# Slots of a three-layer interaction network dealt in another order, and low passes up to two slots late

**Profiler page.** The page is one execution under the profiler, slowest core; times in us unless marked ns, Lnnn a source line. Parts: engine busy times, 40 slices in busy tenths (PEclk is TensorE's granted clock), DMA queues, the critical chain, the costliest instruction groups (busy, mean ns, idle before and its releaser), DMA issues.

```text
span 2519.9 us, 34423 instructions
## 1 busy us (share of the span) xinstructions
PE 2280.7 (91%) x8256; PEld 1536.7 (61%) x8256; DVE 2020.1 (80%) x1222; ACT 1479.6 (59%) x1670; POOL 2127.8 (84%) x900
## 2 busy tenths in 40 slices
PE   2899999999999999999999999999999999999998
PEld 1566666666666666666666666666666666666665
DVE  3687888888878878878888888788788788888886
ACT  2556656656556566566566565565665665665655
POOL 1688888888888888888888888888888888888888
PEclk9999999999999999999999999999999999999999
DMA  8998888887887888887888888878878888888780
GB/s 196 224 209 202 187 201 192 190 199 188 190 203 184 189 195 191 192 206 180 202 193 188 204 179 194 203 187 188 204 179 195 200 186 200 189 193 198 188 181 17
DMA packets 100919, 477.84 MB, mean 190 GB/s; under 512 B 35288, under 2 KB 37822, under 8 KB 52456
## 3 DMA queue, kind: packets, MB, share of 16 engines
q1 hardware_dynamic: 98496, 475.99, 81.3%
q10 hardware_dynamic: 2408, 1.68, 0.2%
HBM read 475.50 MB, written 15.91 MB: 195 GB/s over the span
## 4 chain that ended last, share of the span: by engine, by line
DVE 36%; PE 19%; issue 18%; ACT 16%; POOL 10%; DVEq 1%; DMA 1%; ACTq 0%; POOLq 0%
DVE z L591 26%; ACT z_h L473 12%; POOL z_l L601 10%; PE acc L380 8%; DVE z_l L601 6%; PE acc L387 6%; PE acc L401 5%; DVE z_psum L591 3%; ACT h L478 3%; DMA x_bc<-w_rows 1%; ACT direct L482 0%; DVEq L565 0%; ACTq L471 0%; DVEq L595 0%; ACTq L534 0%
## 5 line engine op out<-in xcount | busy, mean ns | idle before, releaser
L601 POOL TENSOR_TENSOR z_l<-z,z_h 128x1024 fp32r<-128x1024 f32 (+1 forms) x896 | 2127.6, 2401 | 387.7 <-ACT z_h L473 379.9
L591 DVE TENSOR_TENSOR z<-x_bc,h 128x2048 f32<-128x2048 f32 x576 | 1308.6, 2281 | 332.0 <-PE acc L401 181.9
L473 ACT ACTIVATE z_h<-z 128x1024 fp32r<-128x1024 f32 (+1 forms) x896 | 920.7, 1055 | 895.9 <-DVE z L591 894.3
L387 PE MATMUL acc<-z_h,w_h 128*128 128x512 f32 (+1 forms) x2240 | 901.6, 403 | 234.5 <-ACT z_h L473 231.7
L387 PE MATMUL acc<-z_h,w_l 128*128 128x512 f32 (+1 forms) x2240 | 887.6, 396 | 0.0
L401 PE MATMUL acc<-z_l,w_h 128*128 128x512 f32 (+1 forms) x2240 | 840.1, 454 | 1.3 <-POOL z_l L601 1.3
L380 PE MATMUL acc<-z,w_f 128*128 128x512 f32 (+1 forms) x1536 | 722.1, 592 | 0.0
L387 PEld LDWEIGHTS acc<-z_h,w_h 128*128 128x128 f32 (+1 forms) x2240 | 422.0, 188 | 387.0 <-ACT z_h L473 253.5
L401 PEld LDWEIGHTS acc<-z_l,w_h 128*128 128x128 f32 (+1 forms) x2240 | 412.3, 189 | 277.8 <-POOL z_l L601 115.7
L387 PEld LDWEIGHTS acc<-z_h,w_l 128*128 128x128 f32 (+1 forms) x2240 | 422.5, 189 | 95.8
L380 PEld LDWEIGHTS acc<-z,w_f 128*128 128x128 f32 (+1 forms) x1536 | 290.5, 189 | 218.9 <-issue 184.5
(11 more groups left out here) (13 smaller groups left out, 52.1 us busy)
## 6 DMA issues: line engine op xcount, KB each, us to landing
x_bc<-x_halves SPq DMA_DIRECT2D x640, 512.0 KB, 12.8
x_g<-x_pairs SPq DMA_DIRECT2D x64, 1638.0 KB
x_f<-x_pairs SPq DMA_DIRECT2D x64, 234.0 KB
x_pairs<-in_x_t SPq DMA_DIRECT2D x64, 78.0 KB
x_halves<-in_x_t SPq DMA_DIRECT2D x64, 40.0 KB
x_pairs<-in_x_t SPq DMA_DIRECT2D x64, 40.0 KB
x_halves<-in_x_t SPq DMA_DIRECT2D x64, 38.0 KB
out_y<-y_sum SPq DMA_DIRECT2D x128, 16.0 KB, 13.5
```

Of the source, the lines that this page charges most:

```text
L387: m = nc.tensor.matmul(a[:, :], part[s.layer][0:k, w, :], z_h[0:k, slot, j, :], start=t == 0 and part is w_h, stop=False)
L473: nc.scalar.activation(z_h[0:r, slot, 0:n, :], z_of(s)[0:r, 0:n, :], ACT.Copy).then_inc(zh_made, 1)
L591: nc.vector.tensor_tensor(out, in0, in1, ALU.mult).then_inc(z_made, len(mine))
L601: engine.tensor_tensor(z_l[0:r, lo, 0:n, :], z_of(s)[0:r, 0:n, :], z_h[0:r, hi, 0:n, :], ALU.subtract).then_inc(done, 1)
```

**Starting point.**

| | before |
|---|---|
| median of 3 runs (lowest to highest) | 2522.59 us (2521.82 to 2525.02) |
| the profiled execution, its span | 2521.68 us, 2519.9 us |
| TensorE busy, share of the span | 2280.7 us, 91% |
| GpSimd busy | 2127.8 us, 84% |
| VectorE busy | 2020.1 us, 80% |
| ScalarE busy | 1479.6 us, 59% |
| mean granted TensorE clock | 0.996 |

**Computes.**

```python
x = r_x                                  # (2048, 39, 16)
h = x
for W, b in ((W0, b0), (W1, b1), (W2, b2)):
    z = einsum('bfd,bgd->bfgd', x, h)    # h has 39 fields, then 64
    cur = relu(einsum('bfgd,fgl->bld', z, W) + b)      # l = 128
    h, direct = cur[:, :64], cur[:, 64:] # the last layer: direct = cur
    outs.append(direct)
y = concatenate(outs, axis=1).sum(-1)    # (2048, 256)
```

**Patch.** The kinds of slots are dealt anew. In a period there were 14 P, 4 V and 6 F slots (28, 7 and 12 tiles); there are now 14 P, 5 V and 5 F slots (28, 10 and 9 tiles). More products are of one slot: 17 products a period where there were 14, and 12 of them go to the three places of z where 10 did. The first part of layer 2 has 14 tiles and the second 6, where they had 12 and 8. Places of z, z_h and z_l are dealt by one function, `turns`. A split slot's third pass on TensorE, which ran behind the high passes of the next slot, now runs up to two slots late, and is caught up at each F slot. The ReLUs and the sum stand at other distances from their layers.

```diff
-L1_PRODUCTS = [("P", "P"), ("P", "F"), ("V",), ("P", "P"), ("P", "F"), ("V",)]
-L0_PRODUCTS = [("V",), ("P", "F"), ("V",)]
-L2A_PRODUCTS = [("P", "P"), ("F", "P"), ("P", "F")]
-L2B_PRODUCTS = [("P", "F"), ("P", "P")]
-
-FIRST_PLACES = [1, 2, 0, 1, 2, 0, 1, 2, 1]
-MID_PLACES = [0, 1, 2, 0, 1, 2, 0, 1, 2, 1]
-LAST_PLACES = [0, 1, 2, 0, 1, 2, 0, 1, 2, 0, 1]
+
+L1_PRODUCTS = [("V",), ("P",), ("P",), ("P", "P"), ("V",), ("F", "P"), ("P", "F")]
+L0_PRODUCTS = [("V",), ("P",), ("P", "F")]
+L2A_PRODUCTS = [("P",), ("V",), ("P", "F"), ("P",), ("F", "P")]
+L2B_PRODUCTS = [("V",), ("P", "P")]
+PLACES = 3
 ZH_RING = 6
 ZL_RING = 4
 GROUP = 4
 NGROUP = T1 // GROUP
-NA = 3
+NA_TILES = 2 * sum(len(kinds) for kinds in L2A_PRODUCTS)
+NA = NA_TILES // GROUP
+
+RELU_L1 = 4
+RELU_L2 = 5
+RELU_L0 = 6
+X_F_AT = 8
+SUM_AFTER = 8
+
+LATE = 2
...
-def slots_of(parts, places):
-
-    out, at = [], iter(places)
-    n = 0
+    high: Any
+    low: Any
+
+
+def turns(total, ring):
+
+
+    rest = total % ring
+    return iter([n % ring for n in range(total - rest)] + [(ring - rest + 1) // 2 + n for n in range(rest)])
+
+
+def slots_of(parts):
+
+
+    kinds = [kind for part in parts for product in part[3] for kind in product]
+    at = turns(len([product for part in parts for product in part[3] if product != ("V",)]), PLACES)
+    high, low = (turns(len([kind for kind in kinds if kind != "F"]), ring) for ring in (ZH_RING, ZL_RING))
+    out, n = [], 0
     for layer, ahead, tile, products in parts:
-        for kinds in products:
-            place = None if kinds == ("V",) else next(at)
-            for j, kind in enumerate(kinds):
+        for product in products:
+            place = None if product == ("V",) else next(at)
+            for j, kind in enumerate(product):
                 tiles = tuple(t for t in (tile, tile + 1) if t < (T0 if layer == 0 else T1))
-                out.append(Slot(layer, ahead, kind, tiles, n, j, place))
+                split = kind != "F"
+                out.append(Slot(layer, ahead, kind, tiles, n, j, place, next(high) if split else None, next(low) if split else None))
                 tile += len(tiles)
             n += 1
     return out
 
 
-NA_TILES = NA * GROUP
-FIRST = slots_of([(0, 0, 0, L0_PRODUCTS), (1, 0, 0, L1_PRODUCTS), (0, 1, 0, L0_PRODUCTS), (2, 0, 0, L2A_PRODUCTS)], FIRST_PLACES)
-MID = slots_of([(1, 0, 0, L1_PRODUCTS), (2, -1, NA_TILES, L2B_PRODUCTS), (0, 1, 0, L0_PRODUCTS), (2, 0, 0, L2A_PRODUCTS)], MID_PLACES)
-LAST = slots_of([(1, 0, 0, L1_PRODUCTS), (2, -1, NA_TILES, L2B_PRODUCTS), (2, 0, 0, L2A_PRODUCTS), (2, 0, NA_TILES, L2B_PRODUCTS)], LAST_PLACES)
-PER = len(MID)
-assert len(FIRST) == len(LAST) == PER
+FIRST = slots_of([(0, 0, 0, L0_PRODUCTS), (1, 0, 0, L1_PRODUCTS), (0, 1, 0, L0_PRODUCTS), (2, 0, 0, L2A_PRODUCTS)])
+MID = slots_of([(1, 0, 0, L1_PRODUCTS), (2, -1, NA_TILES, L2B_PRODUCTS), (0, 1, 0, L0_PRODUCTS), (2, 0, 0, L2A_PRODUCTS)])
+LAST = slots_of([(1, 0, 0, L1_PRODUCTS), (2, -1, NA_TILES, L2B_PRODUCTS), (2, 0, 0, L2A_PRODUCTS), (2, 0, NA_TILES, L2B_PRODUCTS)])
...
+def earlier(p, pos, same):
+
+    s = p.slots[pos]
+    before = [(p, at) for at in range(pos - 1, -1, -1)]
+    q = p.before()
+    while q is not None:
+        before += [(q, at) for at in range(len(q.slots) - 1, -1, -1)]
+        for found in before:
+            if same(found[0].slots[found[1]], s, found[0] is p):
+                return found
+        before, q = [], q.before() if p.known else None
+    return next((found for found in before if same(found[0].slots[found[1]], s, True)), None)
+
+
+def high_earlier(p, pos):
+
+    return earlier(p, pos, lambda o, s, here: o.high == s.high)
+
+
+def low_earlier(p, pos):
+
+    return earlier(p, pos, lambda o, s, here: o.low == s.low)
...
+    return earlier(p, pos, lambda o, s, here: o.place == s.place and o.nth == s.nth and not (here and o.product == s.product))
...
         def pe_period(pe, p):
-            late = None
+            late = []
+
+            def same(q, pos):
+                return (p.slots[q].layer, p.slots[q].ahead) == (p.slots[pos].layer, p.slots[pos].ahead)
+
+            def all_begun(q, pos):
+                return any(same(n, q) and T1 - 1 - (T1 - T0) * (p.slots[n].layer == 0) in p.slots[n].tiles for n in range(pos + 1))
+
+            def catch_up(n, pos):
+
+                while len([q for q in late if p.slots[q].kind != "F"]) > n:
+                    q = late.pop(0)
+                    done = 1
+                    while late and p.slots[late[0]].kind == "F":
+                        late.pop(0)
+                        done += 1
+                    pe_low(pe, p, q, done, all_begun(q, pos) and not any(same(n, q) for n in late))
+
             for pos, s in enumerate(p.slots):
                 if p.known and p.v == 0:
-                    if s.layer < 2 and s.tiles[0] == 0 and late is not None:
-                        pe_low(pe, p, late, 1)
-                        late = None
+                    if s.layer < 2 and s.tiles[0] == 0:
+                        catch_up(0, pos - 1)
                     if s.layer == 1 and s.tiles[0] == 0:
                         pe.wait_ge(w_high, 2)
                         pe.wait_ge(w_low, 2)
@@ -417,19 +446,13 @@
                         pe.wait_ge(w_high, 3)
                         pe.wait_ge(w_low, 3)
                         pe.wait_ge(w_f_loaded[2], 16 * len(runs(WHOLE_TILES[2])))
-                m = pe_high(pe, p, pos)
-                if s.kind == "F":
-                    if late is None:
-                        m.then_inc(contracted, 1)
-                    else:
-                        pe_low(pe, p, late, 2)
-                        late = None
+                m = pe_high(pe, p, pos, s.kind == "F" and not late and all_begun(pos, pos))
+                if s.kind == "F" and not late:
+                    m.then_inc(contracted, 1)
                 else:
-                    if late is not None:
-                        pe_low(pe, p, late, 1)
-                    late = pos
-            if late is not None:
-                pe_low(pe, p, late, 1)
+                    late.append(pos)
+                catch_up(0 if s.kind == "F" else LATE, pos)
+            catch_up(0, len(p.slots) - 1)
...
+            end = {(l, a): last_of(p, l, a) for l, a in {(s.layer, s.ahead) for s in p.slots}}
             for pos, s in enumerate(p.slots):
                 act_round(act, p, pos)
-                if first:
-                    if pos == 3:
-                        act_split_w(act, 1)
-                        act.wait_ge(bias_loaded, 48)
-                        act_relu_l0(act, p, 0)
-                    if pos == 8:
-                        act_split_w(act, 2)
-                        act_copy_x_f(act, 1)
-                    if pos == 14:
-                        act_relu_l1(act, p)
-                    if pos == 21:
-                        act_relu_l0(act, p, 1)
-                elif last:
-                    if pos == 12:
-                        act_relu_l1(act, p)
-                    if pos == 16:
-                        act_relu_l2(act, p, -1, acc[1])
-                else:
-                    if pos == 8:
-                        act_copy_x_f(act, p.v + 1)
-                    if pos == 13:
-                        act_relu_l1(act, p)
-                    if pos == 17:
-                        act_relu_l2(act, p, -1, acc[1])
-                    if pos == 21:
-                        act_relu_l0(act, p, 1)
+                if first and pos == end[0, 0]:
+                    act_split_w(act, 1)
+                    act.wait_ge(bias_loaded, 48)
+                    act_relu_l0(act, p, 0)
+                if first and pos == end[0, 0] + 5:
+                    act_split_w(act, 2)
+                    act_copy_x_f(act, 1)
+                if not first and not last and pos == X_F_AT:
+                    act_copy_x_f(act, p.v + 1)
+                if pos == min(end[1, 0] + RELU_L1, min(n for n, s in enumerate(p.slots) if s.layer == 2 and s.ahead == 0) - 1):
+                    act_relu_l1(act, p)
+                if (2, -1) in end and pos == end[2, -1] + RELU_L2:
+                    act_relu_l2(act, p, -1, acc[1])
+                if (0, 1) in end and pos == end[0, 1] + RELU_L0:
+                    act_relu_l0(act, p, 1)
...
+            end = {(l, a): last_of(p, l, a) for l, a in {(s.layer, s.ahead) for s in p.slots}}
             for pos, s in enumerate(p.slots):
-                if s.product == product:
-                    continue
-                product = s.product
-                if s.kind == "V" and low is not None:
-                    low_part(dve, nc.vector, zl_dve, p, low)
-                    low = None
-                dve_product(dve, p, pos)
-                if low is not None:
-                    low_part(dve, nc.vector, zl_dve, p, low)
-                    low = None
-                if s.kind == "V":
-                    low = pos
-                if first and pos == 3:
```

(57 more changed lines are left out.)

**After the run.** The kernel now needs 7.2% less time.

The changed kernel takes 2344.45 us (median of four runs, 2322.4 to 2353.6) against 2522.2 us (2519.17 to 2525.02) for the kernel before: a ratio of 0.928 with a 95% interval of 0.922 to 0.935, so it is faster by 7.2%. The profiled execution took 2322.4 us, its span is 2320.6 us. It was the fastest of the four, 22 us under their median; what follows on waits and periods was measured in it.

A forecast was written before the change was run, and what follows sets the result against it. TensorE was taken to bound the block at 34.8 us; about 0.9 us of waiting made 35.7, so 2.67 x 63 = 168 us less, 2354 us. Range 2308 to 2435 us, 8 times in 10; chance of faster 0.91.

The forecast's parts named there:

- The places of z cause the waits of 2.17 us for GpSimd and 2.88 us for TensorE, and both nearly go: At the seam to layer 1, place 1 is retaken early and VectorE stands; 2.17 and 2.88 us should nearly go.
- 12 products in four full turns: Per block, 12 products take the three z places in turn, so each place comes back only after two other products.
- The wait of 1.81 us for ScalarE: VectorE's wait for ScalarE, 1.81 us in each block, listed among the waits that begin at VectorE.
- Shorter products at the heads of layers shorten each restart: Layers begin with a product of two tiles, half as long as the 2.28 us one, shortening each restart.
- Work moves: Three tiles a block go from whole to split: TensorE 35.3 to 34.8 us, VectorE 31.6 to about 33.4, GpSimd 33.0.
- TensorE sets a floor of 34.8 us and 0.9 us of waiting is added, 35.7: Per block, TensorE's work bounds at 34.8 us; three engines within 2 us of each other leave about 0.9 us waiting.
- The way to the other side: At five V slots VectorE waits for ScalarE, GpSimd starves: 0.5 us a block more, 2554 us; chance of slower 0.06.

**Why the prediction was right, and where it was not.**

**What made the kernel faster.** Mainly VectorE's shorter waits: 6.91 us of idle time in a period of 38.36 us became 1.63 in 35.04, against 1.96 us more work. How little each wait stands alone was seen from both sides. On the old order, moving the quick return of z's places away from the seam between layers 2 and 1 gave 96 us (2426.5 against 2522), moving layer 1's ReLU behind the rounding of the next V slot 77 us (2445.1), and both together no more than the first (2429.3). On the new order, putting that ReLU ahead of the V slot again took 88 us back (2432.5), and a long product at the head of layer 1 took 67 (2412.0). So half of the 178 us is shown to come from waits that one-line edits of the old kernel take away. The other 85 belong to the new order as a whole and are not divided. A part of them may be TensorE's smaller work: by the durations in the trace of the kernel before it is about 0.5 us a period, and with it put back the changed kernel's 34.81 would come to 35.3, more than its period of 35.04 (an estimate). In the old order with both cures TensorE was busy 35.96 of 36.84 us. No run put that work back into the new order. The new distances of layer 2's and layer 0's ReLU and of the sum, and the 14 and 6 tiles of layer 2, were not tried alone either.

**The places of z cause the waits of 2.17 us for GpSimd and 2.88 us for TensorE, and both nearly go: right for the kernel before, incomplete for the new one.** The waits are 0.49 and none after the change. But the reason given, 12 products in four full turns, didn't prove to be what protects the new order: with the regular turn broken again in the changed kernel it took 2333 us, no more than with it (2344, 2322 to 2354). Products of one slot stand there where a place comes back early. They need only half a place, which would explain it; the run with the long head, where a product of two slots waits for its second half, agrees.

**The wait of 1.81 us for ScalarE: named, and given no cause or price. This was the step that was missing.** It was three ReLU operations (2.0 us) queued ahead of a z_h that VectorE needed at once. Moved away alone in the old order it is worth 1.23 us a period, nearly as much as the places (1.52); brought back in the new order it costs 1.71.

**Shorter products at the heads of layers shorten each restart: given no price of its own, and right only in part.** A long head of layer 1 costs 1.39 us a period (36.43 against 35.04). The wait at the head grows from 0.37 to 1.21 us, for the second half of a place; the wait for z_h behind it grows from 0.49 to 0.96 us, for the rounding of two slots instead of one. Only the second is the length of the product by itself.

**Work moves: right.** TensorE was forecast at 34.8 us a period and measured 34.81. That it came so near is partly luck: it started from 35.51 and not 35.3 and fell by 0.70 and not 0.5, and its busy time varies for the same work (35.49 to 35.96 us in the old order, 34.68 to 35.45 in the new one with at most one edit that leaves its work alone). VectorE was forecast at 33.4 and measured 33.41, GpSimd at 33.0 and measured 33.24 (1897.52 of 2000 times 35.04). DMA went to 0.91 of its time, not 0.87, and nothing waited for it in the loop.

**TensorE sets a floor of 34.8 us and 0.9 us of waiting is added, 35.7: wrong engine, and the wait mis-sized.** The traced period is 35.04, only 0.23 above TensorE's busy time. With two matmuls (0.47 us) left out of each period it was still 35.04 us, so in that execution VectorE and the engines it waits for set it: 33.41 of work and 1.63 of waits, where the forecast left VectorE 35.7 - 33.4 = 2.3. That the sum came out near (2354 forecast, 2344 measured, 2322 in the traced execution) is partly luck, owed to TensorE's and VectorE's limits lying this close together.

**The way to the other side** (VectorE waits for ScalarE at each V slot and GpSimd starves behind it) didn't come about: VectorE's waits for z_h at V slots are 0.49 us a period in all.

**Low passes up to two slots late**, to which the prediction gave no price, bring 0.32 us a period in the new order (35.36 with at most one slot), by one trace of each. The old order with them took 2688 us, 6.6% more than without: 1.63 us a period because layer 1's ReLU waits for the late pass of its last slot, and 0.95 us because TensorE's granted clock fell in 33 of 58 periods.

**What to carry to other kernels.**

Where four engines go through the same list in order and none is full, add up one engine's waits over a period, and ask of each which buffer or which queued operation it is for. Then move that operation, or put a product there that doesn't need the buffer, before taking work away: here two matmuls less on an engine that was 99% busy left the traced period as it was, and a ReLU one slot too early cost 1.71 us. Waits in a loop don't add: after each cure read the next trace for what is waited for now. And a freedom (here, to run a pass late) costs where the next step waits for the end of the late part.

**What the runs showed of the hardware.**

In the old order with low passes two slots late, the mean granted TensorE clock of the runs was 0.971 to 0.972, against 0.991 to 0.996 in all other kernels. Windows of that trace (start:end and length, then busy time and count of TensorE, of its weight loads, of VectorE, ScalarE and GpSimd, then TensorE's granted clock, DMA share and GB/s):

```profile
1238.00:1243.00 5.00, 3.17 (x13) 2.10 (x12) 4.49 (x2) 1.54 (x3) 3.71 (x3) 0.97 0.97 208
1243.00:1248.00 5.00, 5.00 (x13) 2.65 (x12) 0.64 (x1) 1.83 (x2) 4.64 (x3) 0.69 1.01 209
1248.00:1253.00 5.00, 3.34 (x13) 2.18 (x12) 5.00 (x4) 2.09 (x2) 3.39 (x2) 1.00 0.94 206
```

After a wait of 1.83 us for z_h, TensorE started again at 1241.74 and worked on, and the granted clock of the window from 1243 to 1248 us was 0.69, a mean between its two levels (1.2 and 2.4 GHz); the F slot in it took 3.53 us where it takes 1.88 at full clock. A second wait, of 1.66 us before 1250.80, had no such fall behind it. Nor had the same wait one period earlier: it took 1.81 us, before 1201.70, and the granted clock from 1201 to 1206 us was 1.00. So the length of the wait doesn't decide whether the clock falls, and what does is not settled by these traces. The price can be read: 41.65 us for a period with the fall against 39.99 without, which is 0.95 of the 2.58 us by which the mean period is above 38.36.

GpSimd's subtraction took 2401 ns in the mean before and 2409 after, though VectorE's busy share rose from 80% to 92%: no contention between the two shows here. Every operation of VectorE in the loop has at most one input in SBUF (h, x_f and the V slots' z lie in PSUM). By the Trainium skill, "SBUF — State Buffer", section "Who interferes with whom", a VectorE instruction with at most one SBUF input, outside the modes that use two ports, doesn't contend with GpSimd; the trace agrees, and no run here tried two SBUF inputs.

The four runs of the changed kernel lie 1.3% apart. Of its three variants near the same period, the one with the broken turn lies within 0.3%, the one with low passes at most one slot late within 1.6% and the one with less work on TensorE within 1.7%; without the longest run of each, the last two lie within 0.8% and 0.02%. The kernels with periods of 36.4 us and more lie within 0.4%. The mean granted clock (0.991 to 0.995) doesn't order them. Only one execution of each was traced, so the reason is open.
